# Spiking network: five steps of a recurrence replaced by five comparisons of its input

## Chip, cores and metric

The kernel runs on one core of a Trainium2 chip. The metric is the device time of one execution in microseconds, the median of several runs; lower is better. Before the change three runs took 3709.45, 3712.29 and 3714.16 us.

## What is computed

A chain of four layers over 4096 tokens (2 sequences of 2048) of width 256, with a layer normalisation after each: softmax attention, a spiking feed-forward network, linear attention with a gated network, and a mixture of experts. The change lies in the second layer:

```
def _L0_ffn_ref(x, W_fc, W_proj):                  # BETA = 0.9, THRESHOLD = 1.0, NUM_STEPS = 5
    h = jnp.square(jax.nn.relu(jnp.einsum('bsd,fd->bsf', x, W_fc)))
    y = jnp.einsum('bsf,df->bsd', h, W_proj)
    def step(mem, _):
        reset = spike_fn(mem - THRESHOLD)          # spike_fn(u) = (u > 0)
        mem_new = BETA * mem + y - reset * THRESHOLD
        return (mem_new, spike_fn(mem_new - THRESHOLD))
    _, spks = jax.lax.scan(step, jnp.zeros_like(y), None, length=NUM_STEPS)
    return jnp.sum(spks, axis=0) / NUM_STEPS
...
x = _layernorm(x + _L0_ffn_ref(x, ...))
```

Every element of y is driven through five steps on its own, with the same input at each step, and what counts is how often it spiked: a number from 0 to 5.

## The kernel before

The program is a row of stages, with a barrier between some of them. The stage of the change is `mix_and_spike` (L680), which lies from about 1620 to 1980 us of the span. It takes the tokens in 8 groups (`GROUPS`) of 4 tiles of 128 tokens, so that a group's tile is 128 partitions x 1024 numbers (4 x 256). All weights lie in SBUF once they are loaded. Numbers are fp32.

Each engine has a hand-written order of work, and groups overlap:

- **TensorE** (L878 on, all 8 groups written out): for group g, `first(g)` waits for the staged input x1 (L900), turns it (8 transposes, L903), waits for ScalarE's copy of the turned tile (L905), and does the first layer in 8 blocks (L909). Then `mix(g + 1)` is the attention's output projection of the next group (L895), and `second(g)` is the second layer, whose output is y (L917). For g up to 4, `spread(g + 3)` (L885) follows. The last group has first and second alone.
- **VectorE** (L804 on), per round: `norms(g + 1)` waits for mix(g + 1), adds (L821), and normalises twice (bn_stats L667, bn_aggr L670, a root that GpSimd makes, L675 four times), which leaves the input of group g + 1; `heads(g + 3)` is one multiplication behind spread (L814), absent in the last rounds; then `spike(g)` waits for ScalarE's copy of y (L832), runs the recurrence (L833 to L840), adds x with a factor of 0.2 (L844) and normalises (L667 to L675). `norms(g + 2)` of the next round stands behind all of it in the queue.
- **ScalarE** (L765 on): copies the turned tile (L769), relu and square of each block (L776, L779), stages x1 for the next `first` (L785, which waits for norms), copies y out of PSUM (L791).
- **GpSimd** (L735 on): the roots (L739) and two sums for the group after the next (L744, L745), which start when norms has ended.

So norms(g + 1) must have ended before first(g + 1) can start, and on VectorE it stands behind spike(g - 1).

The recurrence holds `level` as the negated membrane. Its first two steps are three instructions (L833 to L835), three steps in a loop are three instructions each (L837 to L839), and the last comparison is one (L840): 13 instructions on 128 x 1024 numbers, 10 of which are followed by a wait of VectorE for its own result (`ch.link`); the three of L837 are not (`ch.mark`). `LINKS` (L720) is the number of own marks in a round, from which the waits in the loop count.

Of the kernel before, what the change touches and what calls it, by code (L numbers as in the profile page):

```python
# [11 lines left out]
ALU = mybir.AluOpType  # L12
# [4 lines left out]
P = 128  # L17
BATCH, SEQ, D = 2, 2048, 256
# [11 lines left out]
GT = 4  # L30
# [37 lines left out]
def run_rounds(eng, body, rounds):  # L68


    body(0)
    with eng.Fori(1, rounds) as r:
        body(r)
# [588 lines left out]
def normalise_rows(dve, v, ch, work, src, dst, eps, asked, answered, count):  # L662


    tiles = src.shape[1]
    for t in range(tiles):
        last = ch.mark(v.bn_stats(work.stats[:, t], src[:, t]))  # L667
    hold(dve, ch.sem, last, work.held)
    for t in range(tiles):
        last = ch.mark(v.bn_aggr(work.moments[:, t], work.stats[:, t]))  # L670
    dve.wait_ge(ch.sem, last)
    v.tensor_scalar(work.var[:, 0:tiles], work.moments[:, 0:tiles, 1], eps, None, ALU.add).then_inc(asked, 1)
    dve.wait_ge(answered, count)
    for t in range(tiles):
        last = v.tensor_scalar(dst[:, t], src[:, t], work.moments[:, t, 0:1], work.rstd[:, t:t + 1],  # L675
                               ALU.subtract, ALU.mult)
    return last


def mix_and_spike(nc, io, mem, sem):  # L680


# [2 lines left out]
    with ctx:  # L685
        def sb(name, shape, dt=F32):
            return ctx.enter_context(nc.sbuf_tensor(name, shape, dt))
# [12 lines left out]
        select = sb("select", [P, QB, 2, KD, P])  # L700
        total, plain = sb("total", [P, GT, D]), sb("plain", [P, GT, D])
        x1 = sb("x1", [P, GT, D])
        y, count, rise, level = (sb(n, [P, GT, D]) for n in ("y", "count", "rise", "level"))
        work = Names()
        work.held = sem("c_held")
        work.stats, work.moments = sb("c_stats", [P, GT, 6]), sb("c_moments", [P, GT, 2])
# [10 lines left out]
        f_ready, f_used, h_ready = sem("c_f_ready"), sem("c_f_used"), sem("c_h_ready")  # L717
        y_ready, y_copied = sem("c_y_ready"), sem("c_y_copied")
        dve_s = sem("c_dve")
        LINKS = 41  # L720
        block = ctx.enter_context(nc.Block())

        @block.sync
        def _(sp):
            sp.dma_start(select[:], io.select).then_inc(select_in, 16)
            for dst, src in ((gamma, io.gamma), (beta, io.beta), (wo, io.wo)):
                sp.dma_start(dst[:], src).then_inc(w_in, 16)
            for dst, src in ((wfc, io.wfc), (wproj, io.wproj)):
                sp.dma_start(dst[:], src).then_inc(net_in, 16)

            for dst, src in ((mem.l1q, io.l1q), (mem.l1k, io.l1k), (mem.l1v, io.l1v), (mem.l1g, io.l1g), (mem.l1u, io.l1u)):
                sp.dma_start(dst[:], src).then_inc(next_in, 16)
            sp.wait_ge(next_in, 5 * 16)
# [70 lines left out]
        @block.vector  # L804
        def _(dve):
            v = nc.vector

            def wide(row):
                return row[:, :].unsqueeze(1).to_broadcast([P, GT, D])

            def heads(g):

                dve.wait_ge(spread_ready, g + 1)
                v.tensor_tensor(aT[:, ds(g, 1)].rearrange("p o k t -> p (o k) t"), aT[:, ds(g, 1)].rearrange("p o k t -> p (o k) t"),  # L814
                                mixed[:], ALU.mult).then_inc(heads_ready, 1)

            def norms(g, ch, n):

                dve.wait_ge(w_ready, g + 1)
                dve.wait_ge(sums_ready, 2 * g + 2)  # L820
                v.tensor_tensor(total[:], total[:], mixed[:].rearrange("p a (c d) -> p (a c) d", d=D), ALU.add).then_inc(w_used, 1)  # L821
                dve.wait_ge(w_used, g + 1)
                ch.link(normalise_rows(dve, v, ch, work, total, total, scal[:, 0:1], var_ready, rstd_ready, n))
                ch.link(v.tensor_tensor(total[:], total[:], wide(gamma), ALU.mult))
                ch.link(v.tensor_tensor(total[:], total[:], plain[:], ALU.add))
                normalise_rows(dve, v, ch, work, total, mem.xs[:, ds(GT * g, GT), :], 1e-5, var_ready, rstd_ready,
                               n + 1).then_inc(x1_ready, 1)

            def spike(g, ch, n):


                dve.wait_ge(y_copied, g + 1)  # L832
                ch.link(v.tensor_scalar(count[:], y[:], 1.0, None, ALU.is_gt))  # L833
                ch.link(v.scalar_tensor_tensor(rise[:], y[:], 0.9, y[:], ALU.mult, ALU.add))
                ch.link(v.tensor_tensor(level[:], count[:], rise[:], ALU.subtract))  # L835
                for step in range(3):
                    ch.mark(v.scalar_tensor_tensor(count[:], level[:], -1.0, count[:], ALU.is_lt, ALU.add))  # L837
                    ch.link(v.scalar_tensor_tensor(rise[:], level[:], -0.9, y[:], ALU.mult, ALU.add))
                    ch.link(v.scalar_tensor_tensor(level[:], level[:], -1.0, rise[:], ALU.is_lt, ALU.subtract))  # L839
                ch.link(v.scalar_tensor_tensor(count[:], level[:], -1.0, count[:], ALU.is_lt, ALU.add))  # L840
                xs = mem.xs[:, ds(GT * g, GT), :]

                dve.wait_ge(x1_staged, g + 1)
                ch.link(v.scalar_tensor_tensor(count[:], count[:], 0.2, xs, ALU.mult, ALU.add))  # L844
                normalise_rows(dve, v, ch, work, count, xs, 1e-5, var_ready, rstd_ready, n).then_inc(x2_ready, 1)

            ch = Chain(dve, dve_s)
            red, blue, yellow = (mem.rby[:, i:i + 1] for i in range(3))
            dve.wait_ge(inverted, 1)
            v.tensor_scalar(denom[:, 0], denom[:, 0], mem.out_scale[:, 0:1], None, ALU.mult).then_inc(inverted, 1)  # L850
            heads(0)
            dve.wait_ge(w_in, 3 * 16)
            ch.link(v.tensor_scalar(scal[:, 0:1], blue, 1e-6, 1e-5, ALU.mult, ALU.add))
            ch.link(v.tensor_scalar(scal[:, 1:2], red, 0.1, 1.0, ALU.mult, ALU.add))
            ch.link(v.scalar_tensor_tensor(scal[:, 2:3], yellow, 0.05, scal[:, 1:2], ALU.mult, ALU.add))
            ch.link(v.tensor_scalar(gamma[:], gamma[:], scal[:, 2:3], None, ALU.mult))
            heads(1)
            norms(0, ch, 1)
            heads(2)
            dve.wait_ge(heads_in[1], 16 * (1 + KD))  # L860
            ch.link(v.reciprocal(denom[:, 1], denom[:, 1]))
            v.tensor_scalar(denom[:, 1], denom[:, 1], mem.out_scale[:, 0:1], None, ALU.mult).then_inc(inverted, 1)
            base = ch.n

            def round_of(g, more=True):
                ch = Chain(dve, dve_s, base + LINKS * g)
                norms(g + 1, ch, 3 * g + 3)
                if more:
                    heads(g + 3)
                spike(g, ch, 3 * g + 5)  # L870
                assert ch.n == LINKS, ch.n

            run_rounds(dve, round_of, GROUPS - 3)
            for g in (GROUPS - 3, GROUPS - 2):
                round_of(g, False)
            spike(GROUPS - 1, Chain(dve, dve_s, base + LINKS * (GROUPS - 1)), 3 * GROUPS)

        @block.tensor  # L878
# [63 lines left out]
def linear_attention_and_gate(nc, io, mem, sem):  # L942
# [5 lines left out]
    with ctx:  # L948
# [215 lines left out]
        def _(dve):  # L1164
# [51 lines left out]
            def finish(c):  # L1216

                LINKS = 3
                ch = Chain(dve, S["dve_s"], LINKS * c)
                xs = mem.xs[:, ds(c, 1), :]  # L1220
# [4 lines left out]
                normalise_rows(dve, v, ch, work, res, xs, 1e-5, S["var_ready"], S["rstd_ready"], c + 1).then_inc(S["x_ready"], 1)  # L1225
                assert ch.n == LINKS

# [698 lines left out]
def build(nc, a, out, upto=9):  # L1926
    ctx = ExitStack()
    with ctx:
# [66 lines left out]
        if upto < 3: return  # L1995
        mem.l1q, mem.l1k, mem.l1v, mem.l1g, mem.l1u = (sb(first, f"l1_w{n}", [P, KD, 4 * D]) for n in "qkvgu")
        mix_and_spike(nc, io, mem, sem)
        if upto < 4: return

# [62 lines left out]
```

## Time and profile before

| what | before |
|---|---|
| runs | 3709.45, 3712.29, 3714.16 us |
| the profiled execution, its own time | 3715.3 us |
| its span, first to last instruction | 3713.5 us |
| granted TensorE clock, mean | 0.947 |
| TensorE busy (matmuls) | 3349.6 us, 90% |
| VectorE busy | 2328.5 us, 63% |
| ScalarE busy | 1632.0 us, 44% |
| GpSimd busy | 434.1 us, 12% |

The profiled execution is one more run, with the hardware profiler on. Its own time is 1.8 us over its span. Starts in the trace count from the start of the span. "Granted clock" is TensorE's as a share of full speed: 1.00 is 2.4 GHz and 0.50 is 1.2 GHz. "Busy" adds up the instructions' durations, so an engine can bound a stage although its share over the whole span is far from 100%.

### The profile page before, as it was taken

The page shows a single profiled execution, that of the slowest core. Times are in us where ns is not written, and L with a number is a line of the kernel's source. Part 1 is how long each engine was busy: PE and PEld are TensorE (multiplying, and loading weights), DVE is VectorE, ACT ScalarE, POOL GpSimd, SP SyncE. Part 2 cuts the span into 40 slices and gives each one's busy share as a digit, 9 for nine tenths or more (in the row PEclk, how much of TensorE's full clock was granted, in tenths as well). Part 3 has the DMA queues.
Part 4 walks back from the last instruction along what each step waited for, and adds up shares of the span by engine and source line. Part 5 has one row for each costly group of instructions (what it writes and reads, how often), then busy time and mean ns, then how long its engine had stood idle before and what let it go on. Part 6 is the DMA issues. An engine that isn't in the chain of part 4 may idle for free. (4 is left out here: it accounts for less than half of the span.)

```text
span 3713.5 us, 59458 instructions
## 1 busy us (share of the span) xinstructions
PE 3349.6 (90%) x20244; PEld 2161.7 (58%) x20245; DVE 2328.5 (63%) x3867; ACT 1632.0 (44%) x2064; POOL 434.1 (12%) x485
## 2 busy tenths in 40 slices
PE   6999999999999999969884999999999996399995
PEld 3433333333333333326554999999999986266663
DVE  4789989898989899728875443344443332055554
ACT  3277767676767677732321222222322322122223
POOL 1100000000000000011210111111111110522222
PEclk9799999999999999989997999999999995699998
DMA  4662111112111111030000000000000005322224
GB/s 147 158 115 33 30 31 30 31 30 55 30 31 30 31 30 30 6 122 1 0 1 25 4 4 4 4 4 4 4 3 4 4 5 175 111 42 44 44 44 116
DMA packets 95911, 149.96 MB, mean 40 GB/s; under 512 B 16608, under 2 KB 67040, under 8 KB 92256
## 3 DMA queue, kind: packets, MB, share of 16 engines
q1 hardware_dynamic: 82272, 129.46, 14.5%
q0 software_dynamic: 13440, 17.97, 3.0%
q8 instruction: 110, 1.80, 0.2%
q14 instruction: 89, 0.73, 0.1%
HBM read 99.53 MB, written 57.16 MB: 42 GB/s over the span
## 5 line engine op out<-in xcount | busy, mean ns | idle before, releaser
L537 DVE TENSOR_REDUCE top<-scores 128x1 f32<-128x512 f32 (+1 forms) x2080 | 1278.9, 675 | 147.3 <-PE scores L589 143.2
L517 ACT ACTIVATE probs<-scoresT 128x1024 f32<-128x1024 f32 x1024 | 995.0, 1021 | 373.1 <-PE scoresT L607 370.6
L589 PE MATMUL scores<-kst,qst 48*128 48x512 f32 (+1 forms) x2080 | 788.4, 462 | 48.7 <-DVE top L537 10.9
L589 PEld LDWEIGHTS scores<-kst,qst 48*128 48x128 f32 x2080 | 362.6, 190 | 729.3 <-DVE top L537 681.9
L607 PE MATMUL scoresT<-qst,kst 49*128 49x512 f32 x2048 | 616.6, 433 | 20.9 <-issue 18.4
L621 PE MATMUL outT<-probs,vstage 128*32 128x512 f32 x4096 | 553.3, 613 | 0.2
L607 PEld LDWEIGHTS scoresT<-qst,kst 49*128 49x128 f32 x2048 | 302.8, 188 | 51.1 <-ACT probs L517 23.0
L469 POOL COPY vstage<-values 128x272 f32 (+1 forms) x32 | 13.7, 427 | 1351.5 <-PE outT L621 1351.5
L1178 DVE COPY attn<-B 128x1024 f32<-128x1024 f32 x32 | 39.2, 1224 | 208.4 <-PE B L1303 208.4
L621 PEld LDWEIGHTS outT<-probs,vstage 128*32 128x32 f32 x4096 | 80.9, 108 | 131.9 <-issue 129.3
L1722 POOL DMA_INDIRECT total_out<-m_y,m_x x72 | 111.7, 1552 | 340.2 <-DVE m_y L1784 332.3
L1764 DVE TENSOR_TENSOR m_h<-m_first,e_b 128x512 f32<-128x512 f32 x72 | 49.8, 692 | 150.7 <-PE m_first L1821 150.7
L1303 PE MATMUL A<-d_hT,l_wq 128*128 128x128 f32 x1024 | 127.8, 279 | 11.1 <-DVE wv_low L1238 10.7
L1821 PE MATMUL m_first<-e_w,m_xT 128*128 x288 | 137.2, 599 | 0.3 <-ACT m_xT L1733 0.3
L1835 PE MATMUL m_small<-e_w,m_hT 128*128 x576 | 136.2, 379 | 0.8 <-ACT m_hT L1741 0.8
L1181 DVE TENSOR_TENSOR attn<-A,causal 128x1024 f32<-128x1024 f32 x32 | 39.2, 1224 | 155.7 <-PE A L1340 155.7
L1821 PE MATMUL m_third<-e_w,m_xT 128*128 x288 | 136.4, 596 | 0.0
L1835 PEld LDWEIGHTS m_small<-e_w,m_hT 128*128 128x128 f32 x576 | 109.4, 190 | 46.1 <-issue 35.0
L1738 ACT ACTIVATE m_h<-m_h 128x512 f32<-128x512 f32 x72 | 45.3, 630 | 202.1 <-DVE m_h L1768 202.1
L909 PE MATMUL filled<-x1T,wfc 128*128 128x512 f32 x256 | 121.8, 637 | 8.9 <-ACT x1T L769 8.9
L1766 DVE TENSOR_TENSOR m_h<-m_third,e_b 128x512 f32<-128x512 f32 x72 | 49.9, 692 | 127.3 <-PE m_third L1821 127.3
L1303 PEld LDWEIGHTS A<-d_hT,l_wq 128*128 128x128 f32 x1024 | 122.6, 196 | 11.9 <-DVE wv_low L1238 11.1
(282 smaller groups left out, 5207.9 us busy)
## 6 DMA issues: line engine op xcount, KB each, us to landing
kst<-k_parts SPq DMA_DIRECT2D x192, 128.0 KB, 4.3
qst<-q_parts SPq DMA_DIRECT2D x192, 64.0 KB, 3.5
sorted_x<-in_pad SPq DMA_DIRECT2D x1, 9360.0 KB, 47.8
m_x<-sorted_x SPq DMA_DIRECT2D x72, 130.0 KB, 2.1
q_parts<-probs SPq DMA_DIRECT2D x16, 512.0 KB, 4.4
k_parts<-probs SPq DMA_DIRECT2D x16, 512.0 KB, 4.9
e_w<-in_L_ffn_W SPq DMA_DIRECT2D x2, 4096.0 KB, 20.7
xs<-in_L_attn_x SPq DMA_DIRECT2D x2, 2048.0 KB, 13.9
```

The source lines that it names most:

```text
L517: nc.scalar.activation(probs[:, kt % RING, 1024 * half:1024 * half + 1024], scoresT[:, half], ACT.Exp).then_inc(p_ready, 1)
L537: v.reduce_max(top[:, par, c, n + (cols.start > 0), copy:copy + 1], scores[:, max_bank(k), cols], AX.X).then_inc(m_used, 1)
L589: nc.tensor.matmul(scores[:, max_bank(k), cols], qst[rows, j % RING, P * c:P * c + P], kst[rows, j % RING, 512 * n + cols.start:512 * n + ...
L607: last = nc.tensor.matmul(scoresT[:, half, 512 * copy:512 * copy + 512], kst[rows, j % RING, P * kt:P * kt + P], qst[rows, j % RING, 512 * ...
L621: last = nc.tensor.matmul(outT[32 * q:32 * q + 32], mem.vstage[:, j % 2, kt, :], probs[:, kt % RING, 512 * q:512 * q + 512], start=kt == 0 ...
L909: last = nc.tensor.matmul(filled[:, m % 2], wfc[:, k, P * m:P * m + P], x1T[:, k], start=k == 0, stop=k == KD - 1)
L1303: last = mm(bank(X, i), w[:, k, P * i:P * i + P], hT[:, k], start=k == 0, stop=k == KD - 1)
L1722: nc.gpsimd.indirect_dma_start(io.total, at, y[:, j, :], None, compute_op=ALU.add).then_inc(added[j], 16)
L1764: v.tensor_tensor(h1[:, j], first[:, j], moe.b1[:, ds(e, 1), :].rearrange("p o n -> p (o n)"), ALU.add).then_inc(S["h1_out"], 1)
L1766: v.tensor_tensor(h3[:, j], third[:, j], moe.b3[:, ds(e, 1), :].rearrange("p o n -> p (o n)"), ALU.add).then_inc(S["h3_out"], 1)
L1821: last = mm(bank[:, j], xT[:, j, k], w[:, ds(e, 1), k, :].rearrange("p o n -> p (o n)"), start=k == 0, stop=k == KD - 1)
L1835: last = mm(small[:, j, D:2 * D], hT[:, j, P * k:P * k + P], moe.w2[:, ds(e, 1), k, :].rearrange("p o n -> p (o n)"), start=k == 0, stop=k ...
```

## The change

The recurrence is gone. While the program is built, the host finds by bisection the five smallest fp32 inputs from which on the count is at least 1, 2, 3, 4 and 5 (`spike_levels`), and the kernel counts how many of the five y reaches. `LINKS` falls from 41 to 33, and the tiles `rise` and `level` go. Nothing else of the kernel differs.

```diff
+def spike_count(level):
+    f = np.float32
+    mem, count = f(0.0), 0
+    for _ in range(5):
+        reset = mem - f(1.0) > 0
+        mem = f(0.9) * mem + level - f(reset)
+        count += int(mem - f(1.0) > 0)
+    return count
+
+def spike_levels():
+    levels = []
+    for count in range(1, 6):
+        low, high = 0, int(np.float32(2.0).view(np.int32))
+        while high - low > 1:
+            mid = (low + high) // 2
+            if spike_count(np.int32(mid).view(np.float32)) >= count:
+                high = mid
+            else:
+                low = mid
+        levels.append(float(np.int32(high).view(np.float32)))
+    return levels
+
+SPIKE_LEVELS = spike_levels()
...
-        y, count, rise, level = (sb(n, [P, GT, D]) for n in ("y", "count", "rise", "level"))
+        y, count = sb("y", [P, GT, D]), sb("count", [P, GT, D])
...
-        LINKS = 41
+        LINKS = 33
...
                 dve.wait_ge(y_copied, g + 1)
-                ch.link(v.tensor_scalar(count[:], y[:], 1.0, None, ALU.is_gt))
-                ch.link(v.scalar_tensor_tensor(rise[:], y[:], 0.9, y[:], ALU.mult, ALU.add))
-                ch.link(v.tensor_tensor(level[:], count[:], rise[:], ALU.subtract))
-                for step in range(3):
-                    ch.mark(v.scalar_tensor_tensor(count[:], level[:], -1.0, count[:], ALU.is_lt, ALU.add))
-                    ch.link(v.scalar_tensor_tensor(rise[:], level[:], -0.9, y[:], ALU.mult, ALU.add))
-                    ch.link(v.scalar_tensor_tensor(level[:], level[:], -1.0, rise[:], ALU.is_lt, ALU.subtract))
-                ch.link(v.scalar_tensor_tensor(count[:], level[:], -1.0, count[:], ALU.is_lt, ALU.add))
+                ch.link(v.tensor_scalar(count[:], y[:], SPIKE_LEVELS[0], None, ALU.is_ge))
+                for level in SPIKE_LEVELS[1:]:
+                    ch.link(v.scalar_tensor_tensor(count[:], y[:], level, count[:], ALU.is_ge, ALU.add))
```

## Rows read from the trace of the kernel before

**Rows 1.** Windows of two steady rounds: length, busy us of each engine, clock, DMA.

```profile
1763.59:1802.85 39.26, 34.09 (x128) 23.58 (x128) 33.53 (x59) 11.92 (x19) 8.14 (x5) 1.00 0.00 0
1802.85:1842.12 39.27, 36.46 (x128) 24.93 (x128) 33.56 (x59) 11.91 (x19) 8.14 (x5) 0.91 0.00 0
```

**Rows 2.** Timeline of VectorE, one round: start, us, engine, line [idle before, releaser].

```profile
1763.59 1.21 DVE L814 TENSOR_TENSOR attn<-attn,mixed 128x1024 f32 x1
...
1765.82 1.08 DVE L833 TENSOR_SCALAR count<-y 128x1024 f32<-128x1024 f32 x1 [1.03 <-ACT y L791]
1766.93 3.25 DVE L834 SCALAR_TENSOR_TENSOR rise<-y 128x1024 f32<-128x1024 f32 x1
...
1783.83 1.23 DVE L844 SCALAR_TENSOR_TENSOR count<-count,xs 128x1024 f32<-128x1024 f32 x1 [0.16 <-DVE count L840]
...
1789.64 1.21 DVE L821 TENSOR_TENSOR total<-total,mixed 128x1024 f32<-128x1024 f32 x1
...
1802.85 1.21 DVE L814 TENSOR_TENSOR attn<-attn,mixed 128x1024 f32 x1
```

**Rows 3.** Timeline of GpSimd in the same round, its second sum.

```profile
1766.31 2.79 POOL L745 TENSOR_TENSOR plain<-xs,beta 128x1024 f32<-128x1024 f32 x1
```

**Rows 4.** Timeline of all engines, from mix(1) to the start of first(2).

```profile
1668.21 3.62 PE L895 MATMUL mixed<-wo,attn 128*128 128x256 f32 x16
1671.67 13.98 PE L917 MATMUL spikes<-wproj,hT 128*128 128x256 f32 x64
1671.87 1.22 DVE L821 TENSOR_TENSOR total<-total,mixed 128x1024 f32<-128x1024 f32 x1 [19.16 <-PE mixed L895]
...
1687.21 1.04 PE L903 MATMUL turned<-ident,x 128*128 128x128 f32 x8
1688.55 1.87 DVE L833 TENSOR_SCALAR count<-y 128x1024 f32<-128x1024 f32 x1
1689.36 14.00 PE L909 MATMUL filled<-x1T,wfc 128*128 128x512 f32 x32 [1.11 <-ACT x1T L769]
1690.44 1.23 DVE L834 SCALAR_TENSOR_TENSOR rise<-y 128x1024 f32<-128x1024 f32 x1
...
1706.65 13.98 PE L917 MATMUL spikes<-wproj,hT 128*128 128x256 f32 x64
...
1720.46 1.89 PE L885 MATMUL mixed<-o_denom,select 128*128 128x256 f32 x8
...
1725.55 1.97 PE L903 MATMUL turned<-ident,x 128*128 128x128 f32 x8 [3.20 <-ACT x L785]
```

**Rows 5.** Windows of 4 us after two of TensorE's pauses: the clock is third from last.

```profile
1728.00:1732.00 4.00, 3.37 (x4) 1.51 (x5) 3.97 (x2) 0.57 (x1) 1.75 (x1) 0.52 0.00 0
1924.00:1928.00 4.00, 4.00 (x5) 1.67 (x6) 3.93 (x4) 0.36 (x1) 0.00 (x0) 0.50 0.00 0
```

**Rows 6.** Timeline from norms(7) to the end of the recurrence of the last group.

```profile
1907.19 1.22 DVE L821 TENSOR_TENSOR total<-total,mixed 128x1024 f32<-128x1024 f32 x1
...
1920.50 1.06 ACT L785 ACTIVATE x<-xs 128x1024 f32 x1 [17.61 <-DVE xs L675]
...
1921.61 1.10 PE L903 MATMUL turned<-ident,x 128*128 128x128 f32 x8 [3.13 <-ACT x L785]
...
1923.82 16.95 PE L909 MATMUL filled<-x1T,wfc 128*128 128x512 f32 x32 [1.11 <-ACT x1T L769]
...
1942.49 14.08 PE L917 MATMUL spikes<-wproj,hT 128*128 128x256 f32 x64 [1.72 <-ACT hT L779]
...
1957.66 0.69 DVE L833 TENSOR_SCALAR count<-y 128x1024 f32<-128x1024 f32 x1 [13.79 <-ACT y L791]
1958.39 1.22 DVE L834 SCALAR_TENSOR_TENSOR rise<-y 128x1024 f32<-128x1024 f32 x1
1959.65 1.23 DVE L835 TENSOR_TENSOR level<-count,rise 128x1024 f32<-128x1024 f32 x1
...
1973.13 1.23 DVE L844 SCALAR_TENSOR_TENSOR count<-count,xs 128x1024 f32<-128x1024 f32 x1
```

## The prediction, made before the changed kernel had run

> **What bounds the kernel now.** I read three views in this order: the windows of each engine by round, the timeline of one round on each engine, and the timeline of the last group. The change touches one stage of eight groups, so the shares over the whole span say nothing here.
>
> A steady round takes 39.27 us, in which TensorE is busy for 34.1 to 36.5 us and VectorE for 33.5 us [rows 1]. Neither is full, so the waits decide. VectorE's round runs from one L814 to the next, 39.26 us (1763.59 to 1802.85), and all of it is one queue: it waits 1.03 us for ScalarE's copy of y, the rest of its idle time is the roots that it asks GpSimd for, and norms of the next group starts at 1789.64 straight behind spike's last instruction, although the product it needs has been ready since mix ended [rows 2]. TensorE in turn pauses before each `first`, for example 3.20 us before 1725.55, for the x1 that norms leaves and ScalarE stages [rows 4]. So a group waits on the loop norms, heads, spike, norms on VectorE, and TensorE has slack.
>
> Group 0 shows the stage without that queue. There VectorE had been idle for 19.16 us when mix ended, its L821 started 0.04 us later, and first(1) followed spread at 1687.21 with no pause [rows 4]. That stretch is the template for the changed kernel.
>
> **What the chain of the recurrence costs.** In a steady round it runs from 1765.82 to 1783.83, 18.01 us [rows 2]. In the last group, alone on the chip, it runs from 1957.66 to 1973.13, 15.47 us [rows 6]. The difference is mostly one instruction: L834 reads two SBUF operands and takes 3.25 us in the round, where GpSimd's sum of two SBUF operands runs to 1769.10, against 1.22 us in the last group [rows 2, 3, 6].
>
> The new chain is one tensor_scalar and four scalar_tensor_tensor, each linked. The first is the old L833 with another number and comparison: 0.69 us, 0.73 to the next start. For the four no row shows this pair of operations. The nearest is a linked scalar_tensor_tensor of the same shape, 1.22 us with 1.26 to the next start (1958.39 to 1959.65) [rows 6]. As the bounds of one I take 0.73 us, the pitch of the single-operand form, and 3.29 us, the stretched one [rows 2] with its gap. I take 1.26, since the tile and the two reads are the same and GpSimd is silent there. The new chain alone is then 0.73 + 4 x 1.26 = 5.77 us.
>
> **Rounds: who sets the pace afterwards.** Call S the start of second(g), here S = 1671.67. TensorE comes back to first(g + 1) at 1687.21, S + 15.54, behind second and spread, and from there to the next second takes 19.44 us (to 1706.65) [rows 4]. Its own period, with no pause but the 1.11 us for ScalarE's copy, is 34.98 us.
>
> Does VectorE keep up? In the template its chain starts at 1688.55 = S + 16.88. L833, beside GpSimd's sum, takes 1.87 us, and the next starts 1.89 after it [rows 4]. Then 4 x 1.26 = 5.04 us, and L844 with the normalisation takes 5.81 us (1783.83 to 1789.64) [rows 2]. VectorE is free at S + 29.62, and the next mix ends at S + 34.98 + 0.16 = S + 35.14. It waits 5.5 us, so even one instruction at 3.25 us instead of 1.22 stays hidden. The last link, x1, also comes in time: L821 at S + 0.20, the stage instruction 13.31 us later and the transposes 1.11 us after its start (1907.19, 1920.50, 1921.61) [rows 6], so S + 14.62, before the S + 15.54 at which TensorE is done. TensorE becomes the bound of these rounds.
>
> Now the sum. first(1) stays at 1687.21, since its norms stand ahead of the first spike. Four rounds with a spread give first(5) = 1687.21 + 4 x 34.98 = 1827.13. The last two rounds have no spread, so there x1 ends last, at S + 14.62: 19.44 + 14.62 = 34.06 us each, with a pause of some 0.6 us. first(7) comes at 1895.25 instead of 1921.61 [rows 6]. **Term 1: 26.4 us.** Per round that is about 4.4 of the 9.8 us taken out of the chain; the rest turns into VectorE waiting for mix.
>
> **Term 2, the clock in the last group.** Its first layer takes 16.95 us where the same 32 matmuls took 14.00 at 1689.36 [rows 4, 6], because after the pause of 3.13 us the granted clock is 0.50, the lower of the two levels (1.2 GHz); after the pause of 3.20 us at 1725.55 it is 0.52 over the window [rows 5]. With a pause of 0.6 us I expect 2.4 GHz throughout, as at 1689.36 after 1.11 us. **2.9 us.** The cold starts in earlier groups are hidden behind VectorE today, so curing them gains nothing more than term 1 holds.
>
> **Term 3, the tail.** Behind the last second nothing covers the chain: TensorE is done and the next stage waits at a barrier. 15.47 - 5.77 = **9.7 us.**
>
> **At nothing:** the tiles left out, the shorter code, the new LINKS, and the values. The levels are the exact inputs at which the count of the same recurrence changes (near 0.244, 0.464, 0.686, 0.906 and 1.084, by running it), and no later loop's length depends on a value. Nothing is moved past SP's or GpSimd's queue. GpSimd's two sums start earlier, with norms, and have the 5.5 us of slack and more.
>
> Sum: 26.4 + 2.9 + 9.7 = **39.0 us**. Made against the profiled execution that is 3715.3 - 39.0 = 3676.3 us. That execution lies 3.0 us above the median, 3712.29, from which it would be 3673.3. Part of the 3.0 may be term 2, if the last group finds the higher clock in other runs. I forecast **3674 us**.
>
> **A rule against it.** Between the groups' blocks TensorE pauses for 1.11 us at every copy and is still granted 1.00 over the round from 1763.59 [rows 1], so short pauses cost no clock here. The Trainium skill ("TensorE: Matmul & The Clock Gate", section "A second HAM failure mode: psum-queue depth-cycling") holds that small idle gaps between groups of matmuls, coming often, can make the clock fall and rise again and again. By that rule the denser schedule would still start its groups cold; rival 1 is what it would give.
>
> **Rivals.**
>
> 1. Every group still starts at 1.2 GHz. Transposes at 1.97 instead of 1.04 us and the first layer at about 1.5 us over 14.00 (half of what the last group lost) add 2.4 us to each of six rounds, now on TensorE's path, and term 2 falls away: 39.0 - 14.4 - 2.9 = 21.7 us, 3691. For it: the clock did fall in this stage [rows 5]. Against it: group 1, which had the schedule that I expect, ran its 14.00 us without it. Chance 0.06.
> 2. The rounds don't shorten, because something besides spike paces them (x1 late for another reason, or GpSimd's roots). Only the tail is left: 9.7 us, 3702.6. Against it: VectorE starts norms right behind spike [rows 2]. Chance 0.04.
> 3. **Slower:** the comparisons take much longer than any of their form, in place L833 to L840. The point that decides is (18.01 - 1.89) / 4 = 4.03 us to the next start; above it the loop is longer than before. At 6.5 us, twice the stretched row [rows 2], the chain is 27.9 us: 9.9 us more in each of six rounds and 0.73 + 26.0 - 15.47 = 11.3 in the tail, about +70, or 3782. Against it: the old chain compares and adds in the same form at the usual 1.22. Chance 0.02.
> 4. The change does not do what it says, say because a wait of the new count lands late or the next stage meets its first transfers or clock in a worse phase. The mechanism stays, with up to half of the gain given back: 3693. Chance 0.04.
>
> Two variants of the forecast lie inside it. If the last group alone stays cold, the gain is 36.1 us. If the four comparisons took the single-operand pitch, the tail would gain 2.1 more; at 3.29 each VectorE would need S + 16.88 + 1.89 + 13.16 + 5.81 = S + 37.74, 2.6 us over TensorE in six rounds, and 8.1 more in the tail: a gain of some 15 us, 3697. That end I hold unlikely, since only GpSimd's sum stretched an instruction and it ends within one of them.
>
> **Numbers.** The forecast has 0.84, the rivals 0.06, 0.04, 0.02 and 0.04. The range runs from 3666 (the lowest run, 3709.5, less 39.0 and the 2.1 of quicker comparisons is 3668, and 2 us are left for a later stage) to 3685 (the cold last group against the profiled time, 3679, and a few us of a later stage or of slower comparisons). A measurement of this kernel can tell about 0.2%, 7.4 us, from no change; all cases but rival 3 and the worst of rival 4 gain more than that. Faster 0.95, same 0.03, slower 0.02.
>
> **What would show it.** In the changed profile: five instructions of about 0.7 to 1.9 and 1.22 us per group; VectorE idle for some 5 us before L821 with mix as the releaser; no pause before first(2) to first(5) and about 0.6 us before first(6) and first(7); rounds of 35.0 us; the clock at 1.00 from group 1 to the end of the last second; the last chain 5.8 us long. It would be wrong if rounds stay near 39 us (something else paces them), if TensorE's first layer takes over 15 us in most groups (the clock), or if the stages behind it change their lengths by several us.

## The result, and the profile after

The changed kernel takes 3676.21 us (median of 4 runs, 3671.4 to 3680.96) where the kernel before took 3713.22 us in the same comparison (3709.45 to 3723.01). The ratio is 0.9899, with a 95% interval of 0.9886 to 0.9911, so it is faster by 33 to 42 us. The forecast was 3674, with a range of 3666 to 3685.

The profiled execution has a span of 3678.8 us where the one before had 3713.5. Its page, part 1 (busy us, share of the span, instructions):

```profile
PE 3347.4 (91%) x20244; PEld 2159.6 (59%) x20245; DVE 2248.7 (61%) x3803; ACT 1631.3 (44%) x2064; POOL 433.0 (12%) x485
```

VectorE has 80 us less to do (2328.5 before), in 64 instructions less, 8 for each of the 8 groups. Less than half of those 80 us reaches the time. The window of one steady round (length, busy us of each engine, clock) answers to [rows 1]:

```profile
1766.58:1801.56 34.98, 33.87 (x130) 23.65 (x129) 23.15 (x49) 11.92 (x19) 7.72 (x6) 1.00 0.00 0
```

The round is 34.98 us long and TensorE is busy for 33.87 of them; what is left is its 1.11 us wait for ScalarE's copy. VectorE's 33.5 us have become 23.15. Its timeline in the same round answers to [rows 2]; L843 is the old L814, L862 and L864 are the comparisons, L868 the old L844, L850 the old L821:

```profile
1766.58 1.22 DVE L843 TENSOR_TENSOR attn<-attn,mixed 128x1024 f32 x1 [2.26 <-PE mixed L909]
...
1767.72 2.16 DVE L862 TENSOR_SCALAR count<-y 128x1024 f32<-128x1024 f32 x1
...
1769.91 5.00 DVE L864 SCALAR_TENSOR_TENSOR count<-y,count 128x1024 f32<-128x1024 f32 x4
...
1775.08 1.23 DVE L868 SCALAR_TENSOR_TENSOR count<-count,xs 128x1024 f32<-128x1024 f32 x1 [0.16 <-DVE count L864]
...
1786.01 1.22 DVE L850 TENSOR_TENSOR total<-total,mixed 128x1024 f32<-128x1024 f32 x1 [5.04 <-PE mixed L919]
```

Read the brackets. Before, no bracket stood at L821, because norms followed spike at once. Now VectorE waits 5.04 us there for TensorE's projection, and 2.26 us for spread: the queue that set the pace has gaps, and both name TensorE.

TensorE's timeline, from group 1 to the last group (start, us, line), answers to [rows 4, 6]:

```profile
1696.30 1.04 PE L927 MATMUL turned<-ident,x 128*128 128x128 f32 x8
...
1731.28 1.04 PE L927 MATMUL turned<-ident,x 128*128 128x128 f32 x8
...
1836.22 1.04 PE L927 MATMUL turned<-ident,x 128*128 128x128 f32 x8
...
1870.28 1.09 PE L927 MATMUL turned<-ident,x 128*128 128x128 f32 x8 [0.64 <-ACT x L814]
...
1904.38 1.09 PE L927 MATMUL turned<-ident,x 128*128 128x128 f32 x8 [0.64 <-ACT x L814]
...
1906.59 14.00 PE L933 MATMUL filled<-x1T,wfc 128*128 128x512 f32 x32 [1.11 <-ACT x1T L798]
```

Groups 1 to 5 are 34.98 us apart with no pause, the last two 34.06 and 34.10 with one of 0.64 us, and the last group's first layer takes 14.00 us instead of 16.95.

**Where the time went, by stage.** I cut both traces at the same instructions. The stretch is from the first transposes of group 0 to the start of the last addition of x (L844, now L868):

| stage | before | after | difference |
|---|---|---|---|
| start to first transposes of group 0 | 1649.05 | 1658.14 | +9.1 |
| the stretch | 324.08 | 285.12 | -39.0 |
| last addition to the end | 1740.4 | 1735.5 | -4.8 |
| span | 3713.5 | 3678.8 | -34.7 |

The edit's own stage gained 38.96 us, against a forecast of 39.0. The other two rows hold code that no edit touched. Over the twelve profiled executions of this study the first row lies anywhere from 1643.9 to 1660.9 us. That scatter is larger than most of the effects below, so the experiments are read by the stretch, and the whole time stands beside it.

In the last row the experts' stage, from the first to the last start of the matmuls into m_first (L1821, now L1845), took 429.3 us before and 423.3 us after. These are the two ends of all twelve executions. The two with the old recurrence in every group (before and e6) have 429.3 and 428.9, the other ten 423.3 to 426.4, so a difference of some 3 us that goes with the kernel is not ruled out; its cause stays open. All that lies outside the stretch, taken together, shows no such difference: 3389.4 and 3392.6 us in those two, 3382.4 to 3396.8 in the ten.

### The profile page after: what moved, and what is told of

Read it like the earlier page. It is cut to its first block and busy times, and to the rows that moved or that the text cites. A ratio compares the mean times of both kernels' runs of the same rounds, so it can differ in the third digit from the quotient of the medians.

```text
span 3678.8 us, 59374 instructions
## 1 busy us (share of the span) xinstructions
PE 3347.4 (91%) x20244; PEld 2159.6 (59%) x20245; DVE 2248.7 (61%) x3803; ACT 1631.3 (44%) x2064; POOL 433.0 (12%) x485
## 5 line engine op out<-in xcount | busy, mean ns | idle before, releaser
L1327 PE MATMUL A<-d_hT,l_wq 128*128 128x128 f32 x1024 | 128.5, 280 | 11.6 <-DVE wv_low L1262 11.1
L1845 PE MATMUL m_first<-e_w,m_xT 128*128 x288 | 136.5, 596 | 0.3 <-issue 0.3
L1845 PE MATMUL m_third<-e_w,m_xT 128*128 x288 | 135.5, 593 | 0.0
L933 PE MATMUL filled<-x1T,wfc 128*128 128x512 f32 x256 | 114.3, 605 | 8.9 <-ACT x1T L798 8.9
```

Source lines behind the costliest of these rows:

```text
L933: last = nc.tensor.matmul(filled[:, m % 2], wfc[:, k, P * m:P * m + P], x1T[:, k], start=k == 0, stop=k == KD - 1)
L1327: last = mm(bank(X, i), w[:, k, P * i:P * i + P], hT[:, k], start=k == 0, stop=k == KD - 1)
L1845: last = mm(bank[:, j], xT[:, j, k], w[:, ds(e, 1), k, :].rearrange("p o n -> p (o n)"), start=k == 0, stop=k == KD - 1)
```

## The experiments

| kernel | stretch, us | median, us | ratio to before (95% interval) |
|---|---|---|---|
| before | 324.08 | 3713.2 | |
| changed | 285.12 | 3676.2 | 0.9899 (0.9886 to 0.9911) |
| e1_last_only | 313.21 | 3704.6 | 0.9973 (0.9962 to 0.9984) |
| e2_rounds_only | 295.25 | 3684.3 | 0.9929 (0.9911 to 0.9947) |
| e3_plus3 | 284.98 | 3676.3 | 0.9901 (0.9882 to 0.9920) |
| e4_plus8 | 316.15 | 3704.4 | 0.9983 (0.9969 to 0.9998) |
| e5_pause | 290.43 | 3679.5, one run | |
| e6_no_second_sum (on the kernel before) | 311.09 | 3705.5, one run | |
| e7_mix_early | 277.90 | 3668.3 | 0.9874 (0.9845 to 0.9904) |
| e8_tail_halves | 282.64 | 3674.7 | 0.9894 (0.9864 to 0.9924) |
| e9_both | 275.36 | 3670.2 | 0.9868 (0.9852 to 0.9884) |
| after_again | 285.66 | 3682.0 | 0.9905 (0.9888 to 0.9922) |

The kernel before had medians of 3715.1 us beside e1 to e4, 3714.2 beside e5 to e8, and 3718.9 beside the last two, so the ratios compare better than the medians.

**The two halves of the change, each alone**

```diff
+                if isinstance(g, int) and g == GROUPS - 1:
+                    ch.link(v.tensor_scalar(count[:], y[:], SPIKE_LEVELS[0], None, ALU.is_ge))
...
+                else:
+                    ch.link(v.tensor_scalar(count[:], y[:], 1.0, None, ALU.is_gt))
...
```

The first branch holds the five comparisons, the second the thirteen instructions of before. This is e1; e2 has the condition negated.

> New count in the last group alone, old recurrence in groups 0 to 6. The stretch from the first transposes of group 0 to the last addition of x is 324.1 us in the kernel before and 285.1 in the changed one. Theory: the tail is worth 9.7 us by itself, and the rounds stay at 39.3 us, so the stretch is 314.4 us and the median some 3703 us. Rival (all of the gain is one shift of the queue that needs every group): less than 5 us here.

> New count in groups 0 to 6, old recurrence in the last. Theory: rounds of 35.0 us and a warm last group, but the old chain of 15.5 us at the end: the stretch is 285.1 + 9.7 = 294.8 us, the median some 3686 us. Rival (term 3 overlaps the others): under 290 us.

e1's stretch is 313.21 us, 10.9 less than before, of which 9.7 is the tail. The other 1.2 is the last group's first layer, 15.43 us here and 16.95 in the trace before, less 0.36 for a colder start of group 0 (16.63 against 16.27). e2's stretch is 295.25 us, 10.1 more than the changed kernel's; 0.43 us of that is group 0's cold first layer (16.70 against 16.27), which leaves 9.7. The last group's chain in e2 is the old one without GpSimd or a wait for TensorE; its first and last rows, and the next start behind it, in VectorE's timeline:

```profile
1926.08 0.69 DVE L867 TENSOR_SCALAR count<-y 128x1024 f32<-128x1024 f32 x1 [20.54 <-ACT y L820]
1926.81 1.23 DVE L868 SCALAR_TENSOR_TENSOR rise<-y 128x1024 f32<-128x1024 f32 x1
...
1940.29 1.23 DVE L874 SCALAR_TENSOR_TENSOR count<-level,count 128x1024 f32<-128x1024 f32 x1
1941.55 1.22 DVE L878 SCALAR_TENSOR_TENSOR count<-count,xs 128x1024 f32<-128x1024 f32 x1
```

15.47 us, as before. The halves are 10.9 and 28.8 us (324.08 - 295.25) and the whole is 39.0: they add within 0.8 us, which is the clock of the last group counted in both (1.52), less the two colder starts of group 0. Both rivals fall.

**How much slack VectorE has now**

```diff
                 for level in SPIKE_LEVELS[1:]:
                     ch.link(v.scalar_tensor_tensor(count[:], y[:], level, count[:], ALU.is_ge, ALU.add))
+                if not (isinstance(g, int) and g == GROUPS - 1):
+                    for _ in range(3):
+                        ch.link(v.scalar_tensor_tensor(spare[:], y[:], 1.0, count[:], ALU.is_ge, ALU.add))
```

This is e3; e4 has a range of 8.

> The changed kernel with 3 more comparisons of the same form (into a spare tile) in groups 0 to 6, 3.78 us each group. Theory: VectorE has 4.7 to 5.6 us of idle time before L850 in every round, so all of it is hidden: the stretch stays 285.1 us within 0.3, and the idle time falls to about 1.2 us. Rival (the chain is still on the path): 3.78 us for each of the six chains that norms waits behind, 22.7 us more.

> The changed kernel with 8 more comparisons in groups 0 to 6, which makes 13 instructions again. Theory: VectorE's queue is the bound again, with rounds of about 39.5 us and pauses of 2 to 5 us of TensorE before each first layer; the clock falls after some of them; the tail stays short. Stretch 314 to 318 us, so about 30 us slower than the changed kernel. Rival (the old chain cost more than its instruction time, through its mix of operations): at most half of that.

With three more comparisons in each of seven groups nothing is lost: 284.98 against 285.12 us. Who waited for whom on VectorE shows what paid for them. First the changed kernel, then e3, both from 1670 us to the end of the stage (us in total, times, longest):

```profile
DVE total L850 <- PE mixed L919: 49.5, 7, 19.2
```

```profile
DVE total L850 <- PE mixed L922: 26.7, 7, 19.0
```

The wait for the projection shrinks by 22.8 us; six chains of 3 x 1.26 us are 22.7. Eight more, on the other hand, use up the slack, and the stretch is 316.15 us, 31.0 more, inside the 314 to 318 expected. The time then stands again in TensorE's pause for x1, 1.7 to 3.6 us each time, where 2 to 5 were expected. Who waited for whom on TensorE, first before, then changed, then e4:

```profile
PE turned L903 <- ACT x L785: 19.5, 6, 5.7
```

```profile
PE turned L927 <- ACT x L814: 1.3, 2, 0.6
```

```profile
PE turned L930 <- ACT x L814: 16.7, 6, 3.6
```

So the length of the chain accounts for the time, and the kind of its operations needs no price of its own: in e4 a chain of 18.43 us (1727.11 to 1745.54) gives 39.4 to 39.7 us from one `first` to the next, in the kernel before one of 18.01 us gives 39.0 to 39.4. The prediction put the slack at 5.5 us; the trace of the changed kernel has 4.7 to 5.6.

**What a pause costs the last group**

```diff
+                if isinstance(g, int) and g == GROUPS - 2:
+                    for _ in range(6):
+                        ch.link(v.scalar_tensor_tensor(spare[:], y[:], 1.0, y[:], ALU.is_ge, ALU.add))
                 norms(g + 1, ch, 3 * g + 3)
```

> The changed kernel with 6 extra comparisons (7.6 us) on VectorE ahead of norms(7) alone. Some 4.7 us of it are hidden in the idle time, so x1 of the last group comes 2.9 us later and TensorE pauses for about 3.5 us before its transposes. Theory (a pause of that length costs the clock): the first layer of group 7 starts with a granted clock of 0.50 and takes 15.5 to 17 us instead of 14.0, so the stretch grows by 2.9 + 1.5 to 3 us, to about 290 us. Rival (the slow last group of the kernel before had another cause): 14.0 us and a stretch of 288.0 us.

TensorE's timeline of e5, the last two groups:

```profile
1862.85 1.09 PE L930 MATMUL turned<-ident,x 128*128 128x128 f32 x8 [0.64 <-ACT x L814]
1865.06 14.00 PE L936 MATMUL filled<-x1T,wfc 128*128 128x512 f32 x32 [1.11 <-ACT x1T L798]
...
1899.73 1.26 PE L930 MATMUL turned<-ident,x 128*128 128x128 f32 x8 [3.41 <-ACT x L814]
1902.11 16.58 PE L936 MATMUL filled<-x1T,wfc 128*128 128x512 f32 x32 [1.11 <-ACT x1T L798]
```

A pause of 3.41 us, and the same 32 matmuls take 16.58 instead of 14.00 us; over the first 4 us of them the granted clock is 0.50, where it is 1.00 in the group before. The stretch is 290.43 us, 5.3 more than the changed kernel's: 2.8 of later x1 and 2.6 of clock. So a pause like that of the kernel before (3.13 us) is enough to make the last group slow, in this one execution.

The same length does not do it every time, though. A pause of 1.56 us was enough in group 3 of e1 (granted clock 0.50 over the first 4 us), and one of 1.10 us two rows further was not, in TensorE's timeline of e1:

```profile
1767.74 1.10 PE L937 MATMUL turned<-ident,x 128*128 128x128 f32 x8 [1.56 <-ACT x L814]
1769.95 16.96 PE L943 MATMUL filled<-x1T,wfc 128*128 128x512 f32 x32 [1.11 <-ACT x1T L798]
...
1807.01 1.09 PE L937 MATMUL turned<-ident,x 128*128 128x128 f32 x8 [1.10 <-ACT x L814]
```

In the trace before, pauses of 1.74 and 1.70 us (groups 3 and 5) were followed by 14.00 us. Over all traces here, no first layer behind a pause of 1.1 us or less was slow after group 0, all behind 2 us or more were, and between the two it went either way.

**What stretched L834**

```diff
-                nc.gpsimd.tensor_tensor(plain[:], mem.xs[:, ds(GT * g, GT), :],
-                                        beta[:, :].unsqueeze(1).to_broadcast([P, GT, D]), ALU.add).then_inc(sums_ready, 1)
+                nc.gpsimd.tensor_tensor(plain[:, 0, 0:1], mem.minus_half[:, 0:1], beta[:, 0:1], ALU.add).then_inc(sums_ready, 1)
```

The edit holds for groups 2 to 7 (the condition on the group is not shown). It leaves the offset beta out of these groups.

> The kernel before, with GpSimd's second sum of groups 2 to 7 cut to one number per partition (the offset beta of those groups is left out). Theory: the first scalar_tensor_tensor of the recurrence, 3.25 us in the rounds, is held up by that sum: it takes 1.22 us, rounds fall from 39.3 to 37.2 us and the stretch from 324.1 to about 314 us. Rival (ScalarE's or TensorE's traffic stretches it): 3.25 us and 324 us as before.

With the sum gone, the timeline around the first instructions of the chain in the second round, GpSimd and VectorE:

```profile
1727.82 2.37 POOL L744 TENSOR_TENSOR total<-xs,enc 128x1024 f32 x1 [1.90 <-DVE xs L675]
1729.62 1.12 DVE L836 TENSOR_SCALAR count<-y 128x1024 f32<-128x1024 f32 x1 [1.02 <-ACT y L794]
...
1730.78 1.23 DVE L837 SCALAR_TENSOR_TENSOR rise<-y 128x1024 f32<-128x1024 f32 x1
```

1.23 us in place of 3.25 [rows 2], and all eight of the line are now within 1.224 to 1.226 us. The tensor_scalar stays at 1.12 us where it overlaps the first sum, which is still there; in the next round that sum ends at 1767.53, before the tensor_scalar starts at 1767.99, and the tensor_scalar takes 0.68 us. The stretch falls by 13.0 us to 311.09: five rounds of 2.0 us, and the last group's first layer at 14.00, 2.95 us less. The second part was not in the expected 314. The trace and this run fit what the Trainium skill says ("SBUF — State Buffer", section "Who interferes with whom"): a VectorE instruction with two SBUF inputs and a GpSimd instruction that reads SBUF exclude each other, and the later one waits for the whole of the other. In the row before, L834 ended 1.08 us behind the end of the sum at 1769.10 [rows 2, 3], about its own length.

**Two edits on the new bound**

If TensorE is the bound, its last pauses are worth time, and so is what stands behind its last matmul.

```diff
-                first(g)
-                mix(g + 1)
-                second(g)
-                if g + 3 < GROUPS:
-                    pe.wait_ge(w_used, g + 2)
-                    spread(g + 3)
+                first(g, lambda: mix(g + 1))
+                if g + 3 < GROUPS:
+                    pe.wait_ge(w_used, g + 2)
+                    spread(g + 3)
+                second(g)
```

`first` now runs mix(g + 1) behind its transposes, before it waits for their copy.

> The changed kernel, with another order on TensorE: the projection of the next group stands between the transposes and the first layer (so it covers ScalarE's copy), and spread stands between the first and the second layer (so it covers the squares). Theory: TensorE is now the bound, so its pauses are what is left: the 1.1 us pause goes, x1 comes long before it is needed, and a round takes 33.9 instead of 35.0 us. Stretch about 279 us, 6 us less. Rival (VectorE is the bound or becomes it): 285 us or more.

TensorE's timeline of e7, where the first five rounds have no pause at all (the last two, without spread, wait 1.7 us before the second layer):

```profile
1781.38 1.04 PE L927 MATMUL turned<-ident,x 128*128 128x128 f32 x8
1785.70 13.90 PE L935 MATMUL filled<-x1T,wfc 128*128 128x512 f32 x32
1815.24 1.04 PE L927 MATMUL turned<-ident,x 128*128 128x128 f32 x8
```

33.86 us a round, and a stretch of 277.90, 7.2 us less than the changed kernel; the 1.1 above what was expected is group 0, whose projection now also covers the start at the lower clock (first layer 13.90 us there instead of 16.27). VectorE waits 7.7 us or more for y in every round, so it is not the bound here either. The same order was not tried on the kernel before, where VectorE set the pace.

The second edit cuts the last group's copy of y, comparisons, addition and statistics into halves of two tiles, the first as soon as TensorE has done tiles 0 and 1:

```diff
+                    if g == GROUPS - 1 and t == 1:
+                        last.then_inc(y_ready, 1)
...
+            for half in range(2):
+                two = slice(2 * half, 2 * half + 2)
+                dve.wait_ge(y_copied, GROUPS + half)
+                ch.link(v.tensor_scalar(count[:, two], y[:, two], SPIKE_LEVELS[0], None, ALU.is_ge))
+                for at in SPIKE_LEVELS[1:]:
+                    ch.link(v.scalar_tensor_tensor(count[:, two], y[:, two], at, count[:, two], ALU.is_ge, ALU.add))
...
```

> The changed kernel, with the last group's copy, comparisons, addition and statistics in two halves of two tiles, the first beside the second half of TensorE's last layer. Theory: what follows TensorE's last matmul falls by half of the copy, of the five comparisons, of the addition and of the statistics, about 0.5 + 2.7 + 0.6 + 0.7 = 4.5 us; the last addition comes about 3.8 us earlier. Rival (small instructions cost nearly as much as large ones): under 2 us.

From ScalarE's last copy to the final normalisation's start it takes 11.35 us in the changed kernel (1936.43 to 1947.78) and 7.21 us here (1931.18 to 1938.39), 4.1 less, where 4.5 were expected. The term that was off is the price of a half: the four comparisons take 2.87 us for 5.00 of the whole, the addition 0.69 for 1.23, and the copy 0.60 for 1.02, each more than half. The last addition starts 2.8 us earlier after the copy (3.99 us behind it instead of 6.83), not 3.8: that figure counted half of the addition, which lies behind its start. In the whole time alone this would not be seen: the interval of its ratio covers the changed kernel's.

> The changed kernel with both edits at once: the projection ahead of the first layer and spread ahead of the second, and the last group's tail in halves. Theory: one shortens the rounds that TensorE sets, the other what follows its last matmul, so they add: the stretch to the last normalisation's root falls by about 7.2 + 4.5 us against the changed kernel, median 3664 to 3666 us where the changed kernel has 3676. Rival (the halves' waits on VectorE hold up the last rounds): no more than the 7 us of the first edit.

> The changed kernel itself, once more, beside the combined one on the same chip: 3676 us within 3, stretch 285.1 us within 0.5; what differs between its profiles lies in the attention stage ahead and in the experts' stage behind, and changes sign from one execution to the next.

Up to the final normalisation's start the combined kernel's stretch is 278.58 us against 289.64 in the changed kernel: 11.1 us less, the two edits' 7.2 and 3.8 together (e8's 4.1 less 0.36 us for its colder group 0). That is 0.6 less than the 7.2 + 4.5 expected, since the halves gave less; the median of 3670.2 lies above the expected 3664 to 3666, beside a changed kernel that was slower too. In the whole time it is at 0.9868 (0.9852 to 0.9884) of before, and the changed kernel beside it at 0.9905 (0.9888 to 0.9922), 11.9 us apart in the medians. The changed kernel came out at 3682 instead of within 3 us of 3676, beside a kernel before that was also 5.7 us slower than in the first comparison. Its profiled execution reached group 0 at 1660.9 us, the latest of all, with a stretch of 285.66, just outside the 0.5 I had allowed; the excess is the first layer of group 0, 16.80 us instead of 16.27. The combined version is faster than both kernels; by the ratios it is not told apart from e7 alone.

## Why the prediction was right, point by point

- **The chain.** 15.47 us alone was to become 5.77: the last group has 1937.49 to 1943.26, 5.77 us.

```profile
1937.49 0.69 DVE L862 TENSOR_SCALAR count<-y 128x1024 f32<-128x1024 f32 x1 [20.55 <-ACT y L820]
...
1943.26 1.23 DVE L868 SCALAR_TENSOR_TENSOR count<-count,xs 128x1024 f32<-128x1024 f32 x1
```

  In the rounds with a spread it is 6.9 to 7.4 us (for example 1767.72 to 1775.08), in group 5 it is 8.2, and the first comparison, which I gave at most 1.9 us, takes up to 2.18 beside GpSimd's sum. It stays in the slack. One number beside the sum was wrong: the prediction says that 9.8 us go out of the chain in a round, but its own rows give 18.01 - 1.89 - 5.04 = 11.1. The trace has 10.7 (18.01 to 7.36, rounds 2 to 4).
- **The price of one comparison** with an odd constant, which no row showed, is 1.22 us and 1.26 to the next, as taken. The ends of 0.73 and 3.29 were not needed; one instruction, in group 5, is at 3.26 us beside the sum, and is hidden too.
- **Term 1, the rounds:** 26.4 us. first(7) now follows first(0) by 246.24 us, where it was 272.56: 26.3 us. Group 0's first layer took 16.27 us in both traces; elsewhere it took 16.07 to 16.80 us, so an agreement to a tenth is partly luck. Periods of 34.98 and 34.06 were forecast, 34.98 and 34.06 to 34.10 came. The limit is TensorE, shown by e3 (3.8 us more per group cost nothing), e4 (10.1 us more per group cost 31 in all) and e7 (1.1 us less of pause on TensorE gives 1.1 per round).
- **Term 2, the clock:** 2.9 us in this pair of traces, since the last group took 16.95 and takes 14.00. As a term of the median it was too sure. The kernel before has one trace, but e1 has the same code up to its last chain, and there the last group took 15.43 us behind a pause of 2.94; after a pause of 0.74 us in e6 it took 14.00. So the mean is probably under 2.9 us. That would go the way of the 37.0 us between the medians against 39.0, but with a scatter of some 10 us between runs that difference itself shows nothing.
- **Term 3, the tail:** 9.7 us, by itself in e1 and by its absence in e2.
- **The base.** Against the profiled execution of before the sum gave 3676.3, the median is 3676.2. That is partly luck: the two profiled spans differ by 34.7 us, since 9.1 us were lost ahead of the stage and 4.8 won behind it.
- **The rule against it**, that short gaps would make the clock fall again and again (the Trainium skill, "TensorE: Matmul & The Clock Gate", section "A second HAM failure mode: psum-queue depth-cycling"), does not bite here: with a gap of 1.11 us in each round the granted clock is 1.00 from group 1 on, and every first layer takes 14.00 us. Rival 1 falls with it. Rival 2 falls by the rounds, rival 3 by the duration of the comparisons. Rival 4, in which up to half of the gain is given back, did not come either.
- **A sign of being wrong that did appear:** a stage behind the change that differs by several us. The experts' stage took 6.0 us less. The sum has no term for it; it helped the whole time in this pair of traces, and outside the stretch as a whole nothing of it is seen over the twelve executions.

## What to carry to other kernels

A step-by-step recurrence on an input that does not change can be a function of that input alone; if it only counts, it is a handful of comparisons, and the time it gives back is read from what becomes the next bound, not from the work removed: here 80 us of VectorE's work gave 39. Take the period of the next engine from a stretch of the same trace in which the present bound happened to be absent (group 0 here gave 34.98 us to the hundredth), and price what stands behind the last matmul separately, since nothing hides it. Once the bound has moved, look at the new engine's own pauses: two small reorderings gave 11 us more. Neither was tried on the kernel before; the halves of the tail should pay there too, since the tail was exposed then as well.

## What the runs showed that was not expected

- The same code ahead of the change took 1643.9 to 1660.9 us in twelve executions. A change of 10 us inside a stage stands out at once in its stretch; in the whole time ten runs of e1 give a ratio of 0.9973 (0.9962 to 0.9984) for it.
- The granted clock does not follow the length of a pause alone: 1.56 us was followed by a slow first layer (16.96 us), 1.74 and 1.70 us by fast ones (14.00). What decides in between stays open.
- GpSimd's sum stretched one VectorE instruction by 2.0 us in each of five rounds of the kernel before; taking it away was worth 10 us there. In the changed kernel it stretches the first comparison (up to 2.18 us) and one other (3.26 us), which lies within slack that e3 shows to be free.
